# The mixer of a ViT layer: angles from the middle of each span, decays in three parts, the last doubling added in TensorE

## The diff under test

Each block of 32 steps is now counted from its middle, step 15.5. The angles at 15.5 - m and at its mirror step 15.5 + m differ only in sign, so the kernel writes and reduces 16 angles for each row in place of 32, takes Sin of those 16, and uses them twice. For the first 16 columns the factor `MIRROR` (1 on the cosine's partitions, -1 on the sine's) turns the sign. The last 16 columns of `Z` hold the steps 31 down to 16 (`SLOTS`); the host reorders the channels of the weights and of the output to match. The weights of block 0 are first rotated by 15.5 steps, a fifth power of the angle. All angles are written by ScalarE. The decay of step 0 becomes a memset by GpSimd. ScalarE's order becomes: 16 angles, 15 decays, the Sins, four copies of U, 8 decays, four more copies, 8 decays. The multiplication goes in three parts of 16, 8 and 8 columns. VectorE reduces the turns after the second doubling. The last doubling no longer adds: VectorE makes its four products in two interleaved tables, and TensorE transposes each and adds the two in PSUM.

```diff
+MID = (SPAN - 1) / 2
...
-CONST_W = P + ROWS + SPAN + 1
+CONST_W = P + ROWS + 2
...
-        self.STEPS = self.CONST[:, P + ROWS:P + ROWS + SPAN]
+        self.MIRROR = self.CONST[:, CONST_W - 2:CONST_W - 1]
...
-    COS_POW = POW + LEVELS
-    ANGLES = COS_POW + LEVELS
+    COS_POW = POW + LEVELS + 1
+    ANGLES = COS_POW + LEVELS + 1
     TURN_BANKS = (4, 5, 6, 7)
     QUAD = 4
-    DVE_STEPS = 3
+    PARTS = ((0, SPAN // 2), (SPAN // 2, 24), (24, SPAN))
+    SLOTS = tuple(range(SPAN // 2)) + tuple(range(SPAN - 1, SPAN // 2 - 1, -1))
...
-        self.A = sb("m_angle", [P, NCH, SPAN])
+        self.A = sb("m_angle", [P, NCH, SPAN // 2])
...
-        self.K = sb("m_round", [P, CHGRP, SPAN])
+        self.K = sb("m_round", [P, 2, CHGRP, SPAN // 2])
...
+        self.NPI = sb("m_minus_pi", [P, HN])
+        self.WR, self.WI = sb("m_wr", [P, HN]), sb("m_wi", [P, HN])
...
+        pool.memset(self.Z[:, :, 0], 1.0).then_inc(self.ones, 1)
+
+    def multiply(self, dve, part, g):
+
+        h, (first, last) = slice(g * CHGRP, (g + 1) * CHGRP), self.PARTS[part]
+        z, a = self.Z[:, h, first:last], self.A[:, h, first % (SPAN // 2):(last - 1) % (SPAN // 2) + 1]
+        if g == 0:
+            dve.wait_ge(self.decays, part + 1)
+        if part == 0:
+            dve.wait_ge(self.rotations, g + 1)
+            dve.scalar_tensor_tensor(z, z, self.core.MIRROR, a, ALU.mult, ALU.mult)
+        elif part < len(self.PARTS) - 1:
+            dve.tensor_tensor(z, z, a, ALU.mult)
+        else:
+            dve.tensor_tensor(z, z, a, ALU.mult).then_inc(self.powers, 1)
...
-            spans = step(dve.tensor_scalar(ANG[:, self.POW + k], ANG[:, self.ONE], float(SPAN << k), None, ALU.mult))
+            step(dve.tensor_scalar(ANG[:, self.POW + k], ANG[:, self.ONE], float(SPAN << k), None, ALU.mult))
+        spans = step(dve.tensor_scalar(ANG[:, self.POW + LEVELS], ANG[:, self.ONE], MID, None, ALU.mult))
...
+        need(product)
+        dve.tensor_tensor(W0R, V4[:, 0], V4[:, 1], ALU.add)
+        first = step(dve.tensor_tensor(W0I, V4[:, 2], V4[:, 3], ALU.subtract))
         dve.wait_ge(self.sins, 2)
-        dve.tensor_tensor(self.PR[:, :, :], self.ER[:, :, :], SN[:, cp], ALU.mult)
-        spans = step(dve.tensor_tensor(self.PI[:, :, :], self.ER[:, :, :], SN[:, p], ALU.mult))
-
+        dve.tensor_tensor(self.PR[:, :, :], self.ER[:, :, :], SN[:, self.COS_POW:self.COS_POW + LEVELS], ALU.mult)
+        spans = step(dve.tensor_tensor(self.PI[:, :, :], self.ER[:, :, :], SN[:, self.POW:self.POW + LEVELS], ALU.mult))
+        need(max(first, spans))
+        step(dve.tensor_scalar(self.NPI[:, :], self.PI[:, LEVELS - 1], -1.0, None, ALU.mult))
+        mid_cos, mid_sin = SN[:, self.COS_POW + LEVELS], SN[:, self.POW + LEVELS]
+        dve.tensor_tensor(V4[:, 0], W0R, mid_cos, ALU.mult)
+        dve.tensor_tensor(V4[:, 1], W0I, mid_sin, ALU.mult)
+        dve.tensor_tensor(V4[:, 2], W0I, mid_cos, ALU.mult)
+        product = step(dve.tensor_tensor(V4[:, 3], W0R, mid_sin, ALU.mult))
         need(product)
         dve.tensor_tensor(self.UH[:, :, 0, :, 0], as_g(V4[:, 0]), as_g(V4[:, 1]), ALU.add)
         dve.tensor_tensor(self.UH[:, :, 0, :, 1], as_g(V4[:, 2]), as_g(V4[:, 3]), ALU.subtract).then_inc(self.levels, 1)
         need(spans)
-        def double(k):
+        def double(k, first=0, last=None):
             n = 1 << k
-            s = [P, 2, n, NST]
-            wr, wi = self.UH[:, :, 0:n, :, 0], self.UH[:, :, 0:n, :, 1]
+            last = last or n
+            s = [P, 2, last - first, NST]
+            wr, wi = self.UH[:, :, first:last, :, 0], self.UH[:, :, first:last, :, 1]
             pr, pi = (wide(as_g(t[:, k])[:, :, None, :], s) for t in (self.PR, self.PI))
-            m = [self.M[:, x, :, 0:n] for x in range(4)]
-            dve.wait_ge(self.levels, k + 1)
+            if k == LEVELS - 1:
+                x, y = self.products()
+                m = [t[:, :, first:last, :, i] for i in range(2) for t in (x, y)]
+            else:
+                m = [self.M[:, x, :, 0:n] for x in range(4)]
+            dve.wait_ge(self.levels, k + 1 + (first > 0))
             dve.tensor_tensor(m[0], wr, pr, ALU.mult)
             real = step(dve.tensor_tensor(m[1], wi, pi, ALU.mult))
             dve.tensor_tensor(m[2], wi, pr, ALU.mult)
+            if k == LEVELS - 1:
+                dve.tensor_tensor(m[3], wr, wide(as_g(self.NPI[:, :])[:, :, None, :], s), ALU.mult).then_inc(self.levels, 1)
+                return
             imag = step(dve.tensor_tensor(m[3], wr, pi, ALU.mult))
             need(real)
             dve.tensor_tensor(self.UH[:, :, n:2 * n, :, 0], m[0], m[1], ALU.add)
             need(imag)
             dve.tensor_tensor(self.UH[:, :, n:2 * n, :, 1], m[2], m[3], ALU.subtract).then_inc(self.levels, 1)
-        def angle_steps(steps):
-
-            dve.wait_ge(self.turned, 1)
-            for b in steps:
-                last = dve.tensor_scalar(self.A[:, :, b], core.PS[:, 1, 0:NCH], float(b), core.QUARTER, ALU.mult, ALU.add)
-            last.then_inc(self.dve_angles, 1)
+        def round_turns(g):
+
+            if g == 0:
+                dve.wait_ge(self.angles, 1)
+            else:
+                dve.wait_ge(self.reduced, g - 1)
+            dve.tensor_scalar(self.K[:, g % 2], self.A[:, g * CHGRP:(g + 1) * CHGRP], ROUND, None, ALU.add).then_inc(self.rounded, 1)
         def reduce_turns(g):
-            a, r = self.of_group(self.A, g), self.K[:, :, :].rearrange("p h b -> p (h b)")
-            if g:
-                dve.wait_ge(self.reduced, g)
-            else:
-                dve.wait_ge(self.dve_angles, 1)
-                dve.wait_ge(self.angles, 1)
-            dve.tensor_scalar(r, a, ROUND, None, ALU.add).then_inc(self.rounded, 1)
+            a = self.A[:, g * CHGRP:(g + 1) * CHGRP]
             dve.wait_ge(self.rounded, g + 1)
-            dve.scalar_tensor_tensor(a, r, ROUND, a, ALU.subtract, ALU.subtract).then_inc(self.reduced, 1)
-
-        double(0)
-        angle_steps(range(self.DVE_STEPS))
-        double(1), double(2), double(3)
-        reduce_turns(0), reduce_turns(1)
-        for n in range(4, 8):
-            self.turned_in(dve, dve.tensor_copy, n, self.u_dve)
-        reduce_turns(2), reduce_turns(3)
+            dve.scalar_tensor_tensor(a, self.K[:, g % 2], ROUND, a, ALU.subtract, ALU.subtract).then_inc(self.reduced, 1)
+
+        double(0), double(1)
+        round_turns(0)
         for g in range(NGRP):
-            self.multiply(dve, g)
+            if g + 1 < NGRP:
+                round_turns(g + 1)
+            reduce_turns(g)
+        double(2), double(3, 0, 4), double(3, 4, 8)
+        for g in range(NGRP):
+            self.multiply(dve, 0, g)
+        for part in range(1, len(self.PARTS)):
+            for g in range(NGRP):
+                self.multiply(dve, part, g)
         self.place(dve, dve.tensor_copy, 0, range(self.QUAD // 2, self.QUAD), self.mixed_dve)
+
+    def products(self):
+
+        f = self.M[:, :, :, :, :].rearrange("p x g n s -> p (x g n s)")
+        half = self.M.shape[1] * self.M.shape[2] * self.M.shape[3] * self.M.shape[4] // 2
+        return [f[:, i * half:(i + 1) * half].rearrange("p (g n s r) -> p g n s r", g=2, n=BLOCKS // 2, r=2) for i in range(2)]
...
         def angles(steps):
-            for b in steps:
-                last = act.activation(self.A[:, :, b], PS[:, 0, 0:NCH], ACT.Identity, bias=core.QUARTER, scale=float(b))
+            for m in steps:
+                last = act.activation(self.A[:, :, m], PS[:, 0, 0:NCH], ACT.Identity, bias=core.QUARTER, scale=MID - m)
             return last
-        angles(range(self.DVE_STEPS, self.DVE_STEPS + 2))
+        def decay(slots):
+            for m in slots:
+                last = act.activation(self.Z[:, :, m], PS[:, 0, NCH:2 * NCH], ACT.Exp, scale=float(self.SLOTS[m]))
+            return last
+
+        angles(range(0, 4))
         act.wait_ge(self.turns_in, 2)
         act.activation(self.SN[:, self.POW:], self.ANG[:, self.POW:], ACT.Sin, scale=TWO_PI).then_inc(self.sins, 1)
-        angles(range(self.DVE_STEPS + 2, SPAN)).then_inc(self.angles, 1)
-
-        def decay(steps):
-            for b in steps:
-                last = act.activation(self.Z[:, :, b], PS[:, 0, NCH:2 * NCH], ACT.Exp, scale=float(b))
-            return last
-
-        decay(range(0, SPAN // 2))
-        self.turned_in(act, act.copy, 0, self.u_act), self.turned_in(act, act.copy, 1, self.u_act)
-        decay(range(SPAN // 2, 3 * SPAN // 4))
-        self.turned_in(act, act.copy, 2, self.u_act), self.turned_in(act, act.copy, 3, self.u_act)
-        decay(range(3 * SPAN // 4, SPAN)).then_inc(self.decays, 1)
+        angles(range(4, SPAN // 2)).then_inc(self.angles, 1)
+        act.wait_ge(self.ones, 1)
+        decay(range(1, SPAN // 2)).then_inc(self.decays, 1)
         for g in range(NGRP):
             a = self.of_group(self.A, g)
             act.wait_ge(self.reduced, g + 1)
```

(52 more changed lines are left out.)

## The computation

```python
# x: (8, 256, 64, 2); log_dt: (256,); log_w_real, w_imag: (256, 64); L = 512
dt = exp(log_dt)
Cc = x[..., 0] + 1j * x[..., 1]
w = -exp(log_w_real) + 1j * w_imag
dtA = w * dt[:, None]
Cm = Cc * (exp(dtA) - 1) / w
h = 2 * real(einsum('chn,hnl->chl', Cm, exp(dtA[:, :, None] * arange(512))))
h = concat(cls_tok, h)
h = h + attention(layernorm(h), w_qkv, w_o)
h = h + experts(layernorm(h), Wq, keys, e_down, e_up)
```

## The kernel as it stood

| what | before |
|---|---|
| time, median of 3 runs | 358.77 us |
| the profiled execution | 357.38 us |
| its span on the slowest core (core 4) | 355.5 us |
| spans of the eight cores | 353.1 to 355.5 us |
| busy TensorE / VectorE / ScalarE | 82% / 79% / 72% |
| mean granted clock of TensorE, by core | 0.906 to 0.914 |

### Its profile

The page is one execution under the profiler, slowest core; times in us unless marked ns, Lnnn a source line. Parts: engine busy times, 40 slices in busy tenths (PEclk is TensorE's granted clock), DMA queues, the critical chain, the costliest instruction groups (busy, mean ns, idle before and its releaser), DMA issues.

```text
span 355.5 us, 7879 instructions; the slowest of 8 cores (353.1 to 355.5 us)
## 1 busy us (share of the span) xinstructions
PE 292.0 (82%) x2432; PEld 276.3 (78%) x2432; DVE 281.2 (79%) x613; ACT 255.5 (72%) x667; POOL 5.7 (2%) x32
## 2 busy tenths in 40 slices
PE   0103224589999999999999986999999999999995
PEld 0102114578999999999999986999999999898875
DVE  3999989678787877783777685676799988999952
ACT  0799995475787877783775734279899999799810
POOL 0000000040000000000000000000000000000000
PEclk9999999988888888888888886888999999999999
DMA  6200000025335363361488682000004643523301
GB/s 190 88 1 0 0 0 4 5 63 166 130 134 163 108 184 109 137 184 53 129 255 250 203 264 88 2 1 0 3 32 148 192 144 112 138 100 117 119 4 61
DMA packets 13256, 36.26 MB, mean 102 GB/s; under 512 B 1440, under 2 KB 2592, under 8 KB 13216
## 3 DMA queue, kind: packets, MB, share of 16 engines
q1 hardware_dynamic: 13216, 35.76, 32.0%
HBM read 35.23 MB, written 0.53 MB: 101 GB/s over the span
## 4 chain that ended last, share of the span: by engine, by line
PE 62%; DVE 13%; ACT 13%; issue 8%; DMA 2%; DVEq 0%; ACTq 0%; SPq 0%
PE psum L94 43%; PE psum L1178 6%; ACT m_z L492 4%; ACT m_angle L482 4%; DVE e_v L1351 3%; PE psum L936 2%; PE psum L1197 2%; PE psum L571 2%; ACT e_v L1258 2%; PE psum L534 2%; DMA d_raw<-down_rows 1%; PE psum L1142 1%; DVE e_v L1356 1%; DVE e_w L1445 1%; DMA m_inputs<-mix 1%
## 5 line engine op out<-in xcount | busy, mean ns | idle before, releaser
L1258 ACT ACTIVATE e_v<-e_second,e_first 128x128 f32<-128x128 f32 x256 | 78.1, 394 | 0.0
L94 PE MATMUL psum<-x_high,w_high 128*128 128x258 f32 x176 | 53.6, 304 | 0.0
L94 PE MATMUL psum<-x_low,w_high 128*128 128x258 f32 x176 | 53.5, 304 | 0.0
L94 PE MATMUL psum<-x_high,w_low 128*128 128x258 f32 x176 | 53.4, 304 | 0.0
L1178 PE MATMUL psum<-e_w,w_raw 128*128 128x258 f32 x224 | 53.4, 381 | 0.0
L1351 DVE SCALAR_TENSOR_TENSOR e_v<-e_v,e_tau 128x512 f32<-128x512 f32 x64 | 46.8, 743 | 7.4 <-ACT e_v L1258 6.9
L1178 PEld LDWEIGHTS psum<-e_w,w_raw 128*128 128x128 f32 x224 | 40.4, 190 | 4.6
L187 DVE TENSOR_TENSOR w_low<-w_raw,w_high 128x1024 fp32r<-128x1024 f32 x34 | 41.2, 1217 | 0.6 <-ACT w_high L182 0.6
L94 PE MATMUL psum<-x_high,d_high 128*128 128x258 f32 x128 | 40.2, 314 | 0.0
L94 PEld LDWEIGHTS psum<-x_high,w_high 128*128 128x128 f32 x176 | 38.4, 218 | 0.6
L94 PEld LDWEIGHTS psum<-x_low,w_high 128*128 128x128 f32 x176 | 38.5, 219 | 0.0
(11 more groups left out here) (236 smaller groups left out, 712.2 us busy)
## 6 DMA issues: line engine op xcount, KB each, us to landing
w_raw<-weights SPq DMA_DIRECT2D x50, 512.0 KB, 4.2
d_raw<-down_rows SPq DMA_DIRECT2D x32, 256.0 KB, 4.0
out<-tokens SPq DMA_DIRECT2D x4, 129.0 KB, 2.4
m_inputs<-mix SPq DMA_DIRECT2D x1, 259.0 KB, 3.3
e_keys<-keys SPq DMA_DIRECT2D x2, 128.0 KB, 4.8
constants<-consts SPq DMA_DIRECT2D x1, 96.5 KB, 3.5
```

The lines of the kernel that those rows point to most:

```text
L94: last = pe.matmul(out, w, v, start=start and n == 1, stop=stop and n == 3 * len(terms))
L1258: made = act.activation(self.V[:, i % self.VS, h, r], self.S2[:, y * KH + h], ACT.Identity, bias=self.S1[:, y * KH + h, rg * self.RG + r:r ...
```

## Forecast, written ahead of the run

VectorE and ScalarE were taken to bound the mixer until grow starts at 57.31 us, with all later work needing its tokens. An earlier grow shifts everything behind it: 358.8 - 4.7 = 354.1 us, range 352.2 to 356.4.

## Timing with the edit

New time over old: 0.9902, so faster.

The time fell from 358.70 us (median of 10 runs, 357.12 to 359.11) to 355.01 us (10 runs, 353.31 to 369.53). The ratio is 0.9902, with a 95% interval from 0.9876 to 0.9928, which is 2.6 to 4.4 us. The forecast was 354.1 us. In some executions single cores, one die or all cores run without the long stretch at the granted clock of 0.81 (their mean is 0.95 or more) and are some 12 us shorter, or one die is slower still; the ratio leaves such executions out, and since the times of the experiments mix them, these also give the median span of the cores at 0.95 or more, called the undisturbed cores. The weight lies on where TensorE's grow starts and, for the experiments, on these spans.

The account below looks back on a forecast made before the run.

Parts of the forecast that it names:

- the forecast's walk: Mixer up to grow: ScalarE and VectorE followed step by step after the change, putting grow's start near 52.8 us, not 57.3.
- Start of grow: TensorE's first multiplication in the mixer: claimed to come near 52.8 us instead of 57.3.
- The end of the angles: ScalarE: 12 of the 16 angles, at 0.48 us each, run from 18.9 to 24.7 us.
- the last copy of U: ScalarE, after waiting for TensorE's transposes: claimed to end at 48.4 us.
- the last decays: ScalarE's last 8 decays, for which VectorE waits: claimed to end near 52.1 us.
- the first four copies of U: ScalarE, behind the Sins: four copies at 0.6 us each, ending at 40.4 us.
- the 8 decays behind them: ScalarE, after the first four copies and a third table load: 8 decays ending at 45.3 us.
- VectorE started its multiplications: VectorE, after 7.2 us of halved reduction: multiplications start near 42.5 us, first two parts done by 49.6.
- The 32 accumulating transposes: TensorE, 32 where 16 were: 8 take 1.94 us, so the last group lands near 47.8 us.
- Grow keeps its length: TensorE's grow up to the placing: bound by TensorE's own issue, keeping its 12.9 us.
- everything behind grow shifts by the 4.5 to 4.7 us: All work after grow: claimed to come earlier by the same 4.5 to 4.7 us.
- The strongest way to the other side: TensorE's clock: lower for some 40 us longer, losing about 8 us, giving 362 us; chance of any slower result 0.05.

## Afterwards

### Why the prediction came out right, and where it was off

- **The main cause of the gain is that the angles, the reductions and the Sins were halved.** Grow started 4.8 us earlier and the time fell by 3.7 us. In the table, grow is TensorE's first multiplication of the mixer's tables, and a span is the median over the cores with a mean granted clock of 0.95 or more, next to that of the kernel before measured beside it (the kernel after had none beside it).

| kernel | start of grow | against before | span | beside it, before | difference |
|---|---|---|---|---|---|
| before | 57.11 us | | | | |
| after | 52.31 us | -4.8 us | 339.65 us | (none) | |
| after, all 32 angles put back | 65.41 us | +8.3 us | 351.55 us | 343.65 us | +7.9 us |
| after, decays in one part, groups multiplied one by one | 49.27 us | -7.8 us | 336.25 us | 343.65 us | -7.4 us |
| after, last doubling added by VectorE | 53.65 us | -3.5 us | 339.50 us | 343.65 us | -4.2 us |
| after, both of these (the halving in the new order of work) | 49.31 us | -7.8 us | 335.90 us | 343.65 us | -7.8 us |
| after, 6.0 us more Exp on ScalarE | 57.08 us | 0.0 us | 343.65 us | 343.15 us | +0.5 us |
| after, 7.2 us more rounding on VectorE | 59.78 us | +2.7 us | 346.30 us | 343.15 us | +3.2 us |

  With all 32 angles put back and everything else of the change kept, but for a shared tile for the rounding, grow is 13.1 us later than after the change. With the halving and without the other two parts it is 7.8 us earlier than before. That kernel keeps the new order of work (turns reduced ahead of the last two doublings, all angles and copies of U by ScalarE), which no run took apart from the halving.
- **The halving was needed on both engines.** The forecast walked both. 6.0 us of extra Exp on ScalarE moved grow by 4.8 us; 7.2 us of extra rounding on VectorE moved it by 7.5 us. The long waits of one for the other are there only when one engine is loaded (2.9 us twice on VectorE, 4.2 us in all on ScalarE); after the change ScalarE never waits over 0.35 us and VectorE 1.3.
- **The rest of the change gave part of it back, and the forecast's walk contained that without pricing it.** Decays in three parts, with one more table load of 1.28 us and part-by-part multiplications, bring grow from 49.3 to 53.7 us (+4.3, with the last doubling added by VectorE). Adding the last doubling in TensorE brings it to 52.3 us (-1.3). With the decays in one part that doubling makes no difference (49.3 both ways). So -7.8 + 4.3 - 1.3 = -4.8 us, against the kernel before.
- **Start of grow: forecast 52.8 us and 4.5 us earlier, measured 52.84 on the slowest core and 4.8 earlier in the median.** The end of the angles (24.9 us, 24.7 forecast), the last copy of U (48.4, 48.4) and the last decays (51.9, 52.1) came as walked. In between, terms missed and cancelled, which is luck: the first four copies of U ended at 41.1 us where 40.4 was forecast, as two of them waited for transposes (0.35 and 0.27 us); the 8 decays behind them ended at 46.2 (45.3), and VectorE started its multiplications at 43.4 (42.5) and ended the second part at 50.7 (49.6). The 32 accumulating transposes were mis-sized the other way: 6.56 us where 8 in 1.94 us gave 7.8; they ended near 47.7, against 47.8, since they had also begun later. As VectorE still waited 1.28 us for the last decays, its delay didn't reach grow.
- **Grow keeps its length: right.** 12.86 us on the slowest core after, 12.9 before. In the trace its matmuls come some 128 passes at a time in 1.9 us with 1.4 to 2.0 us of "issue" between (a wait for nothing that the profile shows), while VectorE has long delivered: it is bound by its own issue.
- **The step that came out too large is that everything behind grow shifts by the 4.5 to 4.7 us.** (The walk gave 4.5; the sum took 4.7.) The time fell by 3.7 us (2.6 to 4.4). In the medians of the cores the tokens were placed 4.5 us earlier, and the statistics of the second layer norm still began 4.6 us earlier (212.5 against 217.1 us); only behind that is part of it lost, as the median span is 4.0 us shorter. The spans of the slowest core, 355.5 and 353.2, make the gain look smaller still, but the profiled execution before took 357.38 us, 1.3 below the median. The cores didn't gain alike: core 1 went from 354.5 to 349.8 us and core 3 from 354.6 to 349.7, core 2 from 353.1 to 353.2. Part of that is seen between 205 and 225 us, around the second layer norm (columns: stretch, length, busy us and instructions of PE, PEld, DVE, ACT, POOL, granted clock, DMA share, GB/s). Core 2 before:

```profile
205.00:225.00 20.00, 16.82 (x117) 16.10 (x117) 14.91 (x33) 7.78 (x16) 0.53 (x1) 0.81 0.43 120
```

and core 2 after:

```profile
205.00:225.00 20.00, 15.66 (x99) 14.94 (x99) 12.69 (x29) 6.46 (x13) 0.53 (x1) 0.76 0.30 83
```

  TensorE idles there more than before, and the granted clock falls to 1.2 GHz for 3.4 us of it (0.76 in the mean). Cores 0, 4 and 5 had this fall before and cores 2, 6 and 7 have it after; cores 1 and 3, with it in neither, gained 4.7 and 4.9 us. It is not the whole account: core 5, which lost the fall, and core 7, which got it, both gained 3.2 us. As three cores have it in either kernel, it doesn't explain the missing microsecond either. In the six other kernels of the table the spans moved by what grow moved within 0.7 us, either way, so a shift of grow does reach the end, with a scatter not much smaller than what is missing here. No run isolated it, and that stays open.
- **The strongest way to the other side, a lower clock for 40 us more, didn't come.** The stretch at the granted clock of 0.81 ran from 81.9 to 245.3 us on core 3 before and from 78.1 to 241.2 after: it came some 4 us earlier and was as long, 163 us. There is a new stretch at 0.50, from about 50 to 68 us on the slowest core (and again from 71 to 74) and up to 71 to 75 us on the others, right behind the dense transposes and TensorE's idle time after them, but it costs nothing that the rows show. (The two kernels in which VectorE adds the last doubling read 1.00 from 50 to 65 us.) The kernel after, core 2, 60 to 65 and 65 to 67.5 us, and then the mean's matmuls that begin in it:

```profile
60.00:65.00 5.00, 2.87 (x200) 2.76 (x204) 1.64 (x5) 1.55 (x5) 0.00 (x0) 0.50 0.01 3
65.00:67.50 2.50, 2.50 (x51) 2.29 (x43) 1.73 (x5) 1.75 (x5) 1.75 (x1) 0.50 0.03 7
```
```profile
65.54 2.08 PE L603 MATMUL psum<-tokens,mean_w 128*128 128x128 f32 x8
```

  The same eight matmuls before, with a reading of 1.00:

```profile
70.00:72.00 2.00, 2.00 (x15) 1.78 (x8) 1.72 (x5) 1.74 (x5) 1.74 (x1) 1.00 0.00 0
```
```profile
70.03 2.07 PE L564 MATMUL psum<-tokens,mean_w 128*128 128x128 f32 x8
```

  From the second placing to the first projection it took 8.4 us before and 8.1 after, in the median of the cores. The lower mean clock after (0.88 against 0.91) is therefore no loss that the rows show: the early stretch ran at the same pace, whatever was read there.

### What to carry to other kernels

When two engines pass work to and fro, walk both of them step by step with the durations of the rows, and give each back its freed time in turn to see whether both bind. Before splitting a loop into parts to overlap it, ask what waits on the early part: here the split cost 3.0 us at grow (49.3 against 52.3), as it bought another table load of 1.28 us and kept all of TensorE's groups back until the last part. How much is due to each was not measured. And read the moment that a change moves, and not only the time: the times put the gain of the kernel with the halving and neither of the other parts at 10.7 us, the start of grow and the spans in the table at 7.8.

### What the runs showed of the hardware

- **A switch of ScalarE's tables cost 1.3 us.** In the kernel after the decays end at 33.13 us, the load lies at 33.15 to 34.43, the Sins start at 34.44. The Trainium skill, "ScalarE: Activation LUTs", section "What ACT_TABLE_LOAD costs", has 1283 ns for the load, which the trace matches (1.28 us), and about 1380 ns of drain besides, which it doesn't: no such gap stands around the three loads from 24.89 us on, and the measurement decides. The rule of the Trainium skill, "ScalarE: Activation LUTs", section "Table sets: the hidden batching unit", is to batch calls by table set. The kernel that spared a load by making all decays before the Sins agrees: its grow starts 3.0 us earlier, though the load is only 1.28 us of that.
- **Reads of 1.00 aren't proof of a fast clock.** Until its first record of the clock (at 72 to 80 us on the cores before, 43 to 47 us after) the profile shows 1.00, yet the eight matmuls above took as long at that reading as at 0.50. What shows a clock is the duration: a transpose took 421 to 424 ns in the early stretches of both kernels, and down to 272 ns near the end of the dense run of 32 from 41.18 us on, in which the first record, a rise, falls (47.08 us on core 2). The Trainium skill, "TensorE: Matmul & The Clock Gate", section "What's actually happening", says that the default state is the throttled one; the durations agree.
- **Grow's small matmuls, back to back, are bound by issue.** From the first of the 512 passes to the second placing it takes 12.2 to 12.8 us in every kernel (medians of the cores), whether the groups of VectorE come 2.3 us or 0.6 us apart.
